# Identity products ahead of 15 TensorE pieces in the middle of a two-layer perceiver kernel

### What does this kernel compute?

```python
# x: (4, 128, 128) f32; ctx: (4, 2048, 128) f32
x = x + _L0_xattn_ref(ctx, ctx, _layernorm(x), ...)    # 16 heads of 8, 2048 keys
x = x + _L0_attn_ref(_layernorm(x), ...)               # the a_ pieces: 16 heads, normed q and k
x = x + _L0_ffn_ref(_layernorm(x), ...)                # the f_ and g_ pieces, two layers (DEPTH = 2):
#   per layer: shift, qkv = h @ wqkv, l2norm, rotary, banded softmax attention of 8 heads of 64,
#              x + o @ wo; then shift, layernorm, h @ w1, a * gelu(g), x + h @ w2
x = x + _L1_xattn_ref(ctx, ctx, _layernorm(x), mask, ...)
x = x + _L1_attn_ref(_layernorm(x), ...)
x = x + _L1_ffn_ref(_layernorm(x), ...)                # experts
```

### What does the change do?

A table gives, for 15 pieces of the middle, a number of identity products, 57 in all. Before such a piece PE calls `free` for the piece's bank, does so many products into that bank, and then does the piece as before (the piece writes the bank anew).

```diff
+FILL = {"a_turn_out:00": 2, "f_turn:00": 5, "a_out:01": 4, "f_turn_p:00": 2, "f_weigh:00": 4, "g_last:00": 2, "f_turn:10": 2,
+        "f_turn_qk:10": 5, "f_turn_p:03": 11, "f_weigh:10": 5, "g_last:01": 2, "g_wide:10": 2, "f_val:13": 5, "f_weigh:13": 3,
+        "c_max:06": 3}
...
                 keep_clock(0, KEEP["middle"])
                 for kind, l, i in MIDDLE["PE"]:
+                    if f"{kind}:{l}{i}" in FILL:
+                        keep_clock(free(kind, l, i), FILL[f"{kind}:{l}{i}"])
                     work[kind](l, i)
```

### What does the profiler show before the change?

The page is one execution under the profiler, slowest core; times in us unless marked ns, Lnnn a source line. Parts: engine busy times, 40 slices in busy tenths (PEclk is TensorE's granted clock), DMA queues, the critical chain, the costliest instruction groups (busy, mean ns, idle before and its releaser), DMA issues.

```text
span 682.9 us, 20885 instructions
## 1 busy us (share of the span) xinstructions
PE 604.4 (89%) x8683; PEld 415.4 (61%) x8685; DVE 496.8 (73%) x769; ACT 472.4 (69%) x962; POOL 171.0 (25%) x212
## 2 busy tenths in 40 slices
PE   5988999999999997978688776999999998999997
PEld 3346667567566555654366554656666666657896
DVE  5847798898898624466873777869989899963543
ACT  3766787896896976665763555579789688895522
POOL 3354700620620722603610411035052000000000
PEclk9989999999999999899989999999999999999999
DMA  5647865427474660000000000443424411500000
GB/s 119 194 128 260 191 223 183 140 45 262 131 247 130 197 207 28 2 0 1 1 1 0 1 1 8 117 145 126 122 71 136 139 44 53 160 3 1 1 1 16
DMA packets 33240, 65.50 MB, mean 96 GB/s; under 512 B 11610, under 2 KB 19972, under 8 KB 31732
## 3 DMA queue, kind: packets, MB, share of 16 engines
q1 hardware_dynamic: 33148, 64.18, 31.0%
HBM read 42.18 MB, written 21.25 MB: 93 GB/s over the span
## 4 chain that ended last, share of the span: by engine, by line
PE 54%; DVE 26%; ACT 11%; issue 5%; SPq 1%; DMA 1%; POOL 1%; POOLq 0%; ACTq 0%; DVEq 0%
DVE max_part L2352 13%; PE ps L2047 11%; PE ps L2026 6%; PE ps L1968 5%; ACT probs L2219 5%; PE ps L1946 4%; PE ps L1934 4%; PE ps L968 2%; PE ps L962 2%; PE ps L963 2%; PE ps L839 2%; ACT q_both L2158 1%; PE ps L813 1%; PE ps L860 1%; ACT kstack L1096 1%
## 5 line engine op out<-in xcount | busy, mean ns | idle before, releaser
L2352 DVE TENSOR_REDUCE max_part<-ps 128x2 f32<-128x1024 f32 x256 | 302.1, 1219 | 43.2 <-PE ps L1968 42.7
L2219 ACT ACTIVATE probs<-ps 128x512 f32<-128x512 f32 x512 | 276.0, 596 | 76.5 <-PE ps L2026 73.0
L1968 PE MATMUL ps<-kstack,q_both 52*128 52x512 bf16 x512 | 154.3, 385 | 16.9 <-DVE max_part L2352 12.3
L2047 PE MATMUL ps<-probs,vones 128*9 128x128 f32 x4096 | 163.9, 276 | 2.9 <-ACT sums L2158 1.9
L2026 PE MATMUL ps<-q_both,kstack 52*128 52x128 bf16 x2048 | 157.0, 219 | 1.5 <-ACT ctx_in L1152 0.8
L2047 PEld LDWEIGHTS ps<-probs,vones 128*9 128x9 f32 x4096 | 89.2, 90 | 49.6 <-ACT probs L2219 27.9
L2026 PEld LDWEIGHTS ps<-q_both,kstack 52*128 52x128 bf16 x2048 | 107.5, 94 | 10.8 <-issue 4.3
L1968 PEld LDWEIGHTS ps<-kstack,q_both 52*128 52x128 bf16 x512 | 46.3, 94 | 74.6 <-issue 38.7
L2469 POOL CAST k_part<-k_rest 128x512 bf16<-128x512 f32 x28 | 17.2, 613 | 176.1 <-ACT k_rest L2198 175.1
L1540 POOL TENSOR_TENSOR rstd<-veps,half_neg 128x2 f32<-128x2 f32 x12 | 8.5, 708 | 158.6 <-DVE veps L1413 70.8
L1946 PE MATMUL ps<-wx_v,ctxT 128*128 128x128 f32 x256 | 38.0, 293 | 4.9 <-DVE q_parts L1246 1.6
(11 more groups left out here) (268 smaller groups left out, 836.9 us busy)
## 6 DMA issues: line engine op xcount, KB each, us to landing
kstack<-k_twice SPq DMA_DIRECT2D x124, 128.0 KB, 2.7
k_twice<-k_part SPq DMA_DIRECT2D x16, 512.0 KB, 5.8
k_once<-k_part SPq DMA_DIRECT2D x16, 512.0 KB, 6.6
kstack<-k_once SPq DMA_DIRECT2D x124, 64.0 KB, 2.7
ctx_dram<-ctxT SPq DMA_DIRECT2D x4, 1024.0 KB, 5.0
ctxT<-ctx_dram SPq DMA_DIRECT2D x4, 1024.0 KB, 7.2
ctx_in<-in_ctx SPq DMA_DIRECT2D x3, 1024.0 KB, 5.7
ctx_in<-in_ctx SPq DMA_DIRECT2D x4, 256.0 KB, 3.8
```

The costliest lines, as they stand in the source:

```text
L1968: last = pe.matmul(ps[:, BANK_OF["X", n, m][e], :], q_max[head_rows(e, ROWS), p, n % B, :], kstack[head_rows(e, ROWS), n % 2, p, c * BANK: ...
L2047: last = pe.matmul(ps[32 * i:32 * i + VW, ACC, j * P:(j + 1) * P], vones[:, n % 2, t, 4 * j + i, :], probs[:, s % SLOTS, e, 2 * u + p, :], ...
L2219: act.activation(probs[:, s % SLOTS, e, :, :], ps[:, bank_of(("E", s, e)), :].rearrange("p (t q) -> p t q", t=4), ACT.Exp, scale=HD ** -0. ...
L2352: dve.tensor_reduce(max_part[:, m // CHUNKS % 2, m % CHUNKS, :], ps[:, lo:lo + 2, :], AX.X, ALU.max)\
```

### What were the times without the change?

| | value |
|---|---|
| median of 3 runs | 687.41 us |
| the profiled execution's own time | 684.67 us |
| its span, first to last instruction | 682.9 us |
| mean granted TensorE clock | 0.970 |
| PE busy / DVE busy / ACT busy | 604.4 / 496.8 / 472.4 us |
| chain that ended last: PE / DVE / ACT | 54% / 26% / 11% |

### What was expected?

The prediction took the middle to be bound by the chain through PE, DVE and ACT: 687.4 - 7.5 (lifted low stretches) + 3.2 (late banks) = 683.1, then 683.8 us for new DVE waits; range 680.2 to 687.8.

### What happened to the run time?

About level: a run takes 0.4% less time than it did.

With the change the kernel takes 685.70 us (median of 22 runs, 677.32 to 689.48), against 689.26 us for the kernel before in as many runs (684.11 to 695.82). The ratio is 0.996, 95% interval 0.9940 to 0.9979: faster by 0.4%, about 2.8 us. The ratio leaves the slowest runs of each kernel out, and the medians given here do not; they lie 3.6 us apart. A second comparison on another occasion gave 0.9956 (0.9925 to 0.9987), with 685.60 us (10 runs).

The account below looks back on a forecast made before the run.

Parts of the forecast that it names:

- PE on the chain, slowed after slack stretches: Middle stage: PE's pieces lie on the chain, and after slack its granted clock falls, to 0.50 after 335.4 to 338.8 us.
- the low stretches near 340, 359, 383 and 401 us: Middle: fills lift the clock there, gaining about 2.2, 1.65, about 1.3 and half of 1.4 us of chain.
- The low stretches near 261 and from 284 us on: Near 261 and 284 to 290 us: no fill lies close ahead, so these stretches stay low; no gain counted.
- The lift at 414 us: Middle, around 414 us: the fills lift the low stretch that follows them, gaining 1.65 us of chain.
- The late banks: Six places where the bank frees with the piece's own releasing event: fills delay real work, 0.4 to 0.7 us each, 3.2 together.
- new waits for DVE: Some of the lifted PE time turns into waits for DVE, moving the forecast from 683.1 to 683.8 us.
- faster by over 0.5%: Whole kernel: the outcome given chance 0.49, against 0.39 for within 0.5% and 0.12 for slower.

### Why was the prediction right in its direction and its mechanism, and too high by one lift?

**The main cause.** The change puts 57 products of an identity matrix, whose result nobody reads, ahead of 15 TensorE pieces of the middle. The products keep TensorE's granted clock at its full level, 2.4 GHz, at places where it had fallen to 1.2. With the same 57 products at the same places, but over 8 rows instead of 128, the gain of 0.4% turned into a loss of 1.6% (699.49 us, ratio 1.0158), with the granted clock at 0.50 through a stretch of 6.8 us in which PE (TensorE) was never idle; so the gain is neither from moved pieces nor from busy time as such. Over all runs of the first comparison the mean granted clock was 0.975 with the change; it was 0.965 over 25 runs of the kernel before. In a second session it was 0.975 against 0.966. The middle is measured from the start of four products that both kernels have there to the start of its last down product (the twelve matmuls that end a feed-forward part). It took 166.29 and 167.12 us in two traces with the change, 169.43 and 169.77 us without: 2.9 us less on average, which agrees with 0.4% of 689 us. The time for which the granted clock was at its low level within the middle, read from each trace in stretches of 1 us, goes with the length of the middle:

| | low clock, us | middle, us |
|---|---|---|
| kernel before, two traces | 30.7, 34.1 | 169.43, 169.77 |
| the change, two traces | 17.1, 20.5 | 166.29, 167.12 |
| products at 10 places, the five where the bank comes free late left out | 20.5 | 165.63 |
| products at these five places alone | 20.5 | 166.06 |
| products at the two places near 340 us alone | 41.0 | 171.92 |
| all 57 products, over 8 rows | 44.4 | 177.87 |

Every entry is one execution. The two places near 340 us alone came out above the kernel before, with low stretches mostly where no product had been added, so one trace says little of a kernel's average.

**PE on the chain, slowed after slack stretches.** The prediction took the low stretches near 340, 359, 383 and 401 us of the kernel before as curable and priced them at 2.2, 1.65, 1.3 and half of 1.4 us. From the first trace of one kernel to that of the other, with starts counted from the start of the middle, the pieces behind them gained 2.2, 1.7, 1.1 and 1.4 us, together 6.4. In both traces of the change the clock was at its full level from 298 to 411 us. The low stretches near 261 and from 284 us on, which the prediction expected to stay, stayed.

**The lift at 414 us did not come.** This step failed. The prediction counted 1.65 us there, for a gate (twelve matmuls that start a feed-forward part) that took 4.48 us before. The three identity products ahead of it wait for a bank that DVE frees at the last moment, and the clock had fallen by the time they began: they took 1.45 us, where 0.82 is the price at full clock, and the gate behind them still took 4.53 us. Instead of a gain, the place cost 1.6 us up to the gate in the first trace; the second trace has the same rows, 1.46 and 4.43 us. It is not impossible there: in one execution of a kernel with products at five places only, they took 0.82 us and the gate 2.79.

**The late banks.** The prediction said that the products delay real work where the bank comes free with the event that also starts the piece, and took 3.2 us for six such places, of which it named five. The trace shows 0.3 us left of the delay before the output product near 303 us, 0.35 before the gate near 361 us, 1.1 at the value product near 383 us of which 0.8 came back at once (the down product behind it no longer waits for DVE), 0.8 before the weighing of the values near 401 us, and the 1.6 us just told: 3.3 us. So 6.4 - 3.3 is 3.1, and the middle was measured shorter by 3.14. The sum was near by luck in part. The missing lift of 1.65 us was set off by 0.7 us more than counted at 401 us and by 0.7 us that had been taken off for new waits for DVE, of which the trace shows none (a new wait of 0.3 us for POOL behind the down product is within the 1.1 us of that place). The products near 341 us also had a late bank, which the prediction had missed (they push one group of transposes back by 1.1 us), but the next wait for DVE took that in.

**The total.** The forecast gain was 3.6 us; the ratio gives 2.8, and the medians lie 3.6 us apart. Nearly all of the 1.9 us between the 683.8 us that were predicted and the measured 685.70 is the base: the kernel before had 687.41 us in the 3 runs that the prediction started from and 689.26 us in the 22 of the comparison. The likelier of the stated outcomes, faster by over 0.5%, did not come; 0.4% falls into the next one, which had been given 0.39.

**Which stretches are low differs in part from execution to execution.** The prediction added places as if each execution had the same ones. The same unchanged kernel ran its gate near 360 us at 4.45 us in one trace and at 2.79 in another; against the second trace the 1.7 us at this place are no gain, so the prices above hold for one pair of traces only. The two groups of products near 340 us alone, worth 2.2 us in the trace of the whole change, gave a ratio of 1.0005 (0.9971 to 1.0038) over ten runs: in the one trace of that kernel the clock fell just behind the first five products, and the next eleven took 3.46 instead of 2.54 us. Without the five places with a late bank the kernel had 0.9954 (0.9918 to 0.9990), with these alone 0.9982 (0.9945 to 1.0018). That the second falls short of the 2.5 us lifted near 383 and 401 us because it pays the delays as well is argued, not shown. The scatter is in line with what the Trainium skill states in "TensorE: Matmul & The Clock Gate", section "What's actually happening": the hardware monitor that sets TensorE's clock runs freely and does not start anew with the kernel, so the same kernel shows different numbers of slow matmuls. The two traces of the unchanged kernel agree with it, with 4.45 and 2.79 us.

**What stays open.** How the average gain of 0.4% divides among the 15 places is not settled; intervals of about 0.35% either way are as wide as the parts. Between 8 and 128 rows nothing was tried. Why the stretch after 411 us was low in both traces of the change is not known, and whether products into a bank that is free earlier would lift it was not tried.

### What carries over to other kernels?

A TensorE that waits in short pieces between other engines pays twice, once for the wait and once for half speed behind it; look for equal groups of matmuls that take two different times, and read the granted clock over each. Dense filler products can buy the full clock back, but choose ones like those that did it here: over all 128 rows (those over 8 rows lost 1.6%), short enough for the wait, and into a bank that is free before the event that the piece waits for. Where bank and operand come together, they cost their full time (1.1 us for five), and nearly twice that if the clock has already fallen (1.45 instead of 0.82 us for three). Judge such a change on many runs, with the mean granted clock beside the time, since one trace shows only one draw: here the profiled span rose by 1.2 us while the median fell by 3.6.

### What did the runs show of the hardware?

- A busy PE was not enough for the full clock. With the added products cut to 8 rows, PE was busy for 3.40 of 3.40 us in two stretches in a row, 345.0 to 351.8 us, the second of them with 8-row products alone, and the granted clock was 0.50 in both and in the next one. At full clock these products cost the same as those of 128 rows: five took 1.25 us either way. The nearest counterpart is the kernel with the two groups of 128-row products near 340 us alone: in both the clock fell at about the end of the first five products (at 343.4 and 345.0 us); with 128 rows it was back after 3.6 us, in the midst of the next eleven, and with 8 rows after 10.4 us.
- The Trainium skill states in "TensorE: Matmul & The Clock Gate", section "What's actually happening", that the clock is set by how busy PE has been recently. With busy time as the profile counts it, these runs differ from that: 6.51 us busy of 6.80 went with a clock of 1.00 in the changed kernel (340.6 to 347.4 us), and 6.80 of 6.80 with 0.50 when the products had 8 rows (345.0 to 351.8 us).
- The kernel before has a stretch of that kind itself. In all eight traces, whatever was added, the clock fell at most 1.2 us behind a group of 32 matmuls over 8 rows (2.47 us in the kernel before, from 281.14 us on) and was low for the next 7.0 us, in which PE was busy throughout, in part with more matmuls over 8 rows.
- Rows are not the whole of it: in the changed kernel PE was busy for 6.74 of the 7.00 us from 411.4 us on at 0.51, with 128-row products among its work. In the kernel with the two groups near 340 us alone, PE was busy for all of 326.4 to 329.8 us at 0.50, after small groups with waits of 1.03 and 0.68 us between them.
- Over 25 executions of the unchanged kernel the mean granted clock varied between 0.953 and 0.972 and the time between 683.5 and 694.4 us, and the two go together (correlation -0.85): most of the scatter of this kernel goes with the clock.
